# A two-pass gated attention: early loads of x, a buffer of its own, one shift matmul for two batches, a later load of Wq

### Which function is being tuned?

```python
# x: (16, 64, 64, 512) float32, K = 128
def _gn(v, G=32, eps=1e-5):            # over (h, w, channels of the group)
    g = v.reshape(B_, H_, W_, G, C_ // G)
    return ((g - mean(g)) / jnp.sqrt(var(g) + eps)).reshape(v.shape)

def block(x, Wq, bq, Mk, Mv, bv, gamma, beta):
    q = jnp.einsum('bhwc,dc->bhwd', x, Wq) + bq
    attn = jnp.einsum('bnc,kc->bnk', q.reshape(b, h * w, c), Mk)
    attn = jax.nn.softmax(attn, axis=1)                    # over the tokens
    attn = attn / (1e-9 + attn.sum(axis=2, keepdims=True)) # over k
    out = jnp.einsum('bnk,ck->bnc', attn, Mv) + bv
    mean, var = out.mean(axis=(0, 1)), out.var(axis=(0, 1))
    out = (out - mean) * jax.lax.rsqrt(var + 1e-5) * gamma + beta
    out = out.reshape(b, h, w, c) + x
    return jnp.where(out > 0, out, 0.2 * out)

result = x + block(_gn(x), ...)
```

### What does the change do?

In the second pass the loads of x tiles 12 to 15 are issued with g + 11 instead of g + 8: three steps earlier, one step behind the store of the tile that had the slot; from tile 16 on the loads are issued as before. The scaled x gets a buffer of its own, the attention's slots become 14 of their own and 8 in the stage (22 in all, as before), and GpSimd scales the first two tiles of x ahead of the batch norm's guess, without a wait for the attention's last stores; the scale of batch 0 is spread and copied in an earlier step and another bank. The matmuls and the VectorE operation for the logits' shift run for every second batch on two columns. The load of Wq is issued behind tile 7 of x instead of ahead of tile 2, and its setup matmuls run in steps 8 and 9, two channel blocks each, instead of steps 5 to 8. The last tile's y is stored in two halves.

```diff
...
-A2_MAIN = 18
-A2_SLOTS = A2_MAIN + 4
+A2_MAIN = 14
+A2_SLOTS = A2_MAIN + 8
 HL_SLOTS = 4
...
 X2_AHEAD = 8
+X2_FIRST = 11
+FIRST_LOADS = 4
 GROUP = 1
...
         T_bc = sb("T_bc", [P, 2, CC])
+        xr = sb("xr", [P, 2, 4, CC])
...
         zs = stage[:, 0, :].rearrange("p (s c n) -> p s c n", s=2, c=CM)
-        xr = stage[:, 1, :].rearrange("p (s t c) -> p s t c", s=2, t=4)
...
         gmean_p, gvar_p, dev_p, sq_p = (misc[:, 8 * i:8 * i + CH] for i in range(4))
-        lshift_p = misc[:, 32:33]
+        lshift_p = misc[:, 32:34]
         mean_p = misc[:, 40:40 + CH]
...
         attn2_loaded = [sem(f"attn2_loaded{i}") for i in range(A2_SLOTS)]
+        half_stored = sem("half_stored")
         attnT_ready = sem("attnT_ready")
...
-        def T_p(b):
+        def spread_p(b):
...
             q = n % A2_SLOTS
-            return attn2[:, q, :] if q < A2_MAIN else stage[:, 2, (q - A2_MAIN) * 4 * K:(q - A2_MAIN + 1) * 4 * K]
+            return attn2[:, q, :] if q < A2_MAIN else stage[:, 1 + (q - A2_MAIN) // 4, (q - A2_MAIN) % 4 * 4 * K:((q - A2_MAIN) % 4 + 1) * 4 * K]
...
             for i in range(1, STAGE):
-                if i == 2:
-                    sp.dma_start(WqS, Wq.rearrange("(d p) c -> p d c", p=P)).then_inc(wq_loaded, 16)
                 sp.dma_start(stage[:, i, :], x_st[i]).then_inc(x_loaded[i], 16)
...
                     sp.dma_start(stage[:, n % STAGE, :], x_st[n]).then_inc(x_loaded[n % STAGE], 16)
+                if n == SB - 1:
+                    sp.dma_start(WqS, Wq.rearrange("(d p) c -> p d c", p=P)).then_inc(wq_loaded, 16)
                 n = tile_at(s, LAG_LOGITS)
...
                     q = i % X_SLOTS
+                    if i == NS - 1:
+                        sp.wait_ge(y_ready[0], NS)
+                        sp.dma_start(y_st[i][:, 0:2 * C], ring[:, q, 0:2 * C]).then_inc(half_stored, 16)
+                        sp.wait_ge(y_ready[1], NS)
+                        sp.dma_start(y_st[i][:, 2 * C:4 * C], ring[:, q, 2 * C:4 * C]).then_inc(y_stored[q], 16)
+                        continue
                     for h in range(2):
...
                     sp.dma_start(y_st[i], ring[:, q, :]).then_inc(y_stored[q], 16)
-                for n in range(g + X2_AHEAD, g + X2_AHEAD + GROUP):
-                    if X_SLOTS <= n < NS:
+                for n in (g + X2_FIRST, g + X2_AHEAD):
+                    early = X_SLOTS <= n < X_SLOTS + FIRST_LOADS
+                    if early and n == g + X2_FIRST or X_SLOTS + FIRST_LOADS <= n < NS and n == g + X2_AHEAD:
                         q = n % X_SLOTS
...
                         sp.dma_start(attn2_slot(n), attn_dram[n]).then_inc(attn2_loaded[q], 16)
+            sp.wait_ge(half_stored, 16)
             for q in range(X_SLOTS):
...
-            pool.wait_ge(late_spilled, 16 * LATE_ATTN)
-            pool.wait_ge(gram_done, NS)
             scale_x(0)
+            scale_x(1)
             pool.wait_ge(var_b_ready, 1)
...
                                ALU.mult).then_inc(MvT2_ready, 1)
-            scale_x(1)
             add_constant(0)
...
                     setup1()
-                if 5 <= s < 5 + CH:
-                    setup2(s - 5)
+                if SB <= s < SB + 2:
+                    setup2(2 * (s - SB))
+                    setup2(2 * (s - SB) + 1)
                 if s == 10:
...
                     pe.wait_ge(chan_ready, b + 1)
-                    if b >= 1:
-                        pe.wait_ge(lbias_ready, b)
+                    if b >= 2:
+                        pe.wait_ge(lbias_ready, b // 2)
                     pe.matmul(gmean_p, gavg[:, :], chan[:, :, 0], start=True, stop=True).then_inc(gmean_ready, 1)
...
                 b = batch_at(s, 3)
-                if b is not None:
+                if b is not None and b % 2:
                     pe.wait_ge(shift_ready, b + 1)
                     for c in range(CH):
-                        mm = pe.matmul(lshift_p, AT[:, c, :], shift[:, b, c:c + 1], start=(c == 0), stop=(c == CH - 1))
+                        mm = pe.matmul(lshift_p, AT[:, c, :], shift[:, b - 1:b + 1, c], start=(c == 0), stop=(c == CH - 1))
                     mm.then_inc(lshift_ready, 1)
...
+                if s == NS + LAG_LOGITS:
+                    pe.wait_ge(rstd_ready, B)
+                    pe.wait_ge(lbias_ready, B // 2)
+                    for c in range(CM):
+                        mm = pe.transpose(spread_p(0)[:, c * P:(c + 1) * P], rstd[:, 0, CM + c:CM + c + 1].to_broadcast([P, P]),
+                                          ident[:, :])
+                    mm.then_inc(r_psum, 1)
                 n = tile_at(s, LAG_TURN)
...
                 if b == 0:
-                    pe.wait_ge(r_bc_ready, 1)
+                    pe.wait_ge(*attn_done(NS - 1))
                 else:
...
-                if b == 0:
-                    pe.wait_ge(rstd_ready, B)
-                    pe.wait_ge(*attn_done(NS - 1))
-                else:
-                    pe.wait_ge(Wc_lo_ready, b + 1)
+                pe.wait_ge(Wc_lo_ready, b + 1)
                 for c in range(CM):
-                    mm = pe.transpose(aux_b[:, CC + c * P:CC + (c + 1) * P], rstd[:, b, CM + c:CM + c + 1].to_broadcast([P, P]),
+                    mm = pe.transpose(spread_p(b)[:, c * P:(c + 1) * P], rstd[:, b, CM + c:CM + c + 1].to_broadcast([P, P]),
                                       ident[:, :])
...
                 for c in range(CM):
-                    mm = pe.transpose(T_p(b)[:, c * P:(c + 1) * P], Tcol[:, b, CM + c:CM + c + 1].to_broadcast([P, P]),
+                    mm = pe.transpose(spread_p(b)[:, c * P:(c + 1) * P], Tcol[:, b, CM + c:CM + c + 1].to_broadcast([P, P]),
                                       ident[:, :])
...
-            spread_scale(0)
             turn_attn(0)
...
+                if s == NS + LAG_LOGITS:
+                    act.wait_ge(logits_ready, NS)
+                    act.wait_ge(r_psum, 1)
+                    act.activation(r_bc[:, 0, :], spread_p(0), ACT.Copy).then_inc(r_bc_ready, 1)
                 n = tile_at(s, LAG_XSPLIT)
...
                     act.wait_ge(xr_scaled, SB * (b - 1))
-                if b == 0:
-                    act.wait_ge(logits_ready, NS)
-                act.activation(r_bc[:, b % 2, :], aux_b[:, CC:2 * CC], ACT.Copy).then_inc(r_bc_ready, 1)
+                act.activation(r_bc[:, b % 2, :], spread_p(b), ACT.Copy).then_inc(r_bc_ready, 1)
...
                     act.wait_ge(xr_ready, SB * (b - 1))
-                act.activation(T_bc[:, b % 2, :], T_p(b), ACT.Copy).then_inc(T_bc_ready, 1)
+                act.activation(T_bc[:, b % 2, :], spread_p(b), ACT.Copy).then_inc(T_bc_ready, 1)
...
-            copy_scale(0)
             act.wait_ge(turned, NS)
...
                     dve.wait_ge(nmax_ready, SB * (b + 1))
-                    dve.wait_ge(lbias_ready, b + 1)
+                    dve.wait_ge(lbias_ready, b // 2 + 1)
                     dve.tensor_scalar(nmax_b[:, b % 2, :], nmax[:, b % 2, :], lbias[:, b % 2:b % 2 + 1], None, ALU.subtract,
...
                 b = batch_at(s, 3)
-                if b is not None:
-                    dve.wait_ge(lshift_ready, b + 1)
-                    dve.tensor_tensor(lbias[:, b % 2:b % 2 + 1], bias0[:, :], lshift_p, ALU.subtract).then_inc(lbias_ready, 1)
+                if b is not None and b % 2:
+                    dve.wait_ge(lshift_ready, b // 2 + 1)
+                    dve.tensor_tensor(lbias[:, :], bias0[:, :].to_broadcast([P, 2]), lshift_p, ALU.subtract).then_inc(lbias_ready, 1)
...
```

### What does the profiler show before the change?

The page is one execution under the profiler, slowest core; times in us unless marked ns, Lnnn a source line. Parts: engine busy times, 40 slices in busy tenths (PEclk is TensorE's granted clock), DMA queues, the critical chain, the costliest instruction groups (busy, mean ns, idle before and its releaser), DMA issues.

```text
span 1520.6 us, 27318 instructions
## 1 busy us (share of the span) xinstructions
PE 1455.3 (96%) x9619; PEld 1233.8 (81%) x9619; DVE 1239.7 (82%) x2276; ACT 1033.5 (68%) x1665; POOL 1275.3 (84%) x726
## 2 busy tenths in 40 slices
PE   6899999999999999999998999999999999999996
PEld 6677777778777787777677999999888888888895
DVE  5678888888888888888776888888888878888785
ACT  4678877888778887788664666666555555555564
POOL 0469999989999899999866999998888888888895
PEclk9999999999999999999999999999999999999998
DMA  9656666666666666665587999999999999999996
GB/s 345 222 208 226 224 216 229 219 225 221 218 231 218 227 216 222 228 219 205 191 286 248 367 423 423 422 422 423 423 423 423 423 423 423 423 423 421 424 424 276
DMA packets 98278, 473.38 MB, mean 311 GB/s; under 512 B 10320, under 2 KB 16992, under 8 KB 48992
## 3 DMA queue, kind: packets, MB, share of 16 engines
q1 hardware_dynamic: 98144, 471.65, 79.6%
HBM read 303.83 MB, written 167.77 MB: 310 GB/s over the span
## 4 chain that ended last, share of the span: by engine, by line
PE 62%; SPq 24%; DMA 7%; DVE 2%; issue 1%; POOL 1%; ACT 1%; POOLq 0%; DVEq 0%; ACTq 0%
PE ps L585 14%; PE ps L554 14%; PE ps L592 12%; SPq L385 9%; SPq L390 8%; SPq L395 6%; DMA out_dram<-ring 5%; PE ps L618 4%; PE ps L610 4%; PE ps L711 2%; PE ps L699 2%; DMA ring<-in_x_dram 1%; PE ps L721 1%; PE ps L723 1%; PE ps L722 1%
## 5 line engine op out<-in xcount | busy, mean ns | idle before, releaser
L480 POOL TENSOR_TENSOR stage<-ring,r_bc 128x1024 f32<-128x1024 f32 x128 | 307.0, 2398 | 84.5 <-DMA ring<-in_x_dram 48.8
L1029 DVE BATCH_NORM_STATS2 bnst<-ring 128x6 f32<-128x512 f32 x512 | 316.2, 680 | 52.9 <-ACT ring L796 52.4
L488 POOL TENSOR_TENSOR stage<-stage,T_bc 128x1024 f32<-128x1024 f32 x128 | 306.5, 2395 | 12.6 <-ACT T_bc L872 1.7
L448 POOL TENSOR_TENSOR x_hl<-ring,x_hl 128x1024 fp32r<-128x1024 f32 x123 | 292.6, 2379 | 27.2 <-ACT x_hl L851 27.2
L1136 DVE TENSOR_TENSOR ring<-ps,ring 128x1024 f32<-128x1024 f32 x256 | 300.6, 1215 | 3.5 <-ACT ps L893 1.4
L893 ACT ACTIVATE ps<-ps 128x512 f32<-128x512 f32 x256 | 149.0, 582 | 196.6 <-DVE ps L1130 196.4
L796 ACT ACTIVATE ring<-ps 128x1024 f32<-128x1024 f32 x256 | 248.2, 1021 | 49.7 <-PE ps L554 48.1
L1130 DVE TENSOR_TENSOR ps<-ps,stage 128x512 f32<-128x512 f32 x256 | 177.2, 697 | 116.0 <-POOL stage L488 62.7
L554 PE MATMUL ps<-ident,stage 128*128 128x128 f32 x2048 | 249.7, 276 | 11.2 <-DMA stage<-in_x_dram 8.9
L592 PE MATMUL ps<-x_hl,A_hl 128*128 128x512 f32 x768 | 249.4, 460 | 3.8 <-POOL A_hl L463 3.8
L887 ACT ACTIVATE stage<-ps,Tcol,rstd 128x512 f32<-128x512 f32 x256 | 188.4, 782 | 85.8 <-PE ps L723 85.7
(11 more groups left out here) (140 smaller groups left out, 2652.0 us busy)
## 6 DMA issues: line engine op xcount, KB each, us to landing
stage<-in_x_dram SPq DMA_DIRECT2D x128, 1024.0 KB, 5.0
ring<-in_x_dram SPq DMA_DIRECT2D x128, 1024.0 KB, 21.7
out_dram<-ring SPq DMA_DIRECT2D x128, 1024.0 KB, 21.7
attn_spill<-attn SPq DMA_DIRECT2D x117, 256.0 KB, 2.2
attn<-attn_spill SPq DMA_DIRECT2D x108, 256.0 KB, 20.4
stage<-attn_spill SPq DMA_DIRECT2D x20, 256.0 KB, 20.4
attn_spill<-stage SPq DMA_DIRECT2D x11, 256.0 KB, 4.0
ring<-in_L_conv_Wq_dram SPq DMA_DIRECT2D x1, 1024.0 KB, 8.4
```

The source lines that it names most:

```text
L448: pool.tensor_tensor(x_hl[:, n % 3, 1, :, :].rearrange("p c n -> p (c n)"), ring[:, n % X_SLOTS, (CH - XSPLIT) * ST:CH * ST], x_hl[:, n % ...
L480: pool.tensor_tensor(xr[:, i % 2, :, :], xt, r_bc[:, b % 2, :].unsqueeze(1).to_broadcast([P, 4, CC]), ALU.mult).then_inc(xr_scaled, 1)
L488: pool.tensor_tensor(xr[:, i % 2, :, :], xr[:, i % 2, :, :], T_bc[:, b % 2, :].unsqueeze(1).to_broadcast([P, 4, CC]), ALU.add).then_inc(xr ...
L1029: ins = dve.bn_stats(bnst[:, s // SB % 2, c, s % SB, :], ring[:, s % X_SLOTS, c * ST:(c + 1) * ST])
```

### How fast was the old version?

| | us |
|---|---|
| median of 3 runs | 1520.48 (1520.15 to 1524.84) |
| the profiled execution | 1522.34, span 1520.6 |
| TensorE busy | 1455.3 (96%) |
| TensorE busy in 60 to 80 us of the span | 20.00 of 20.00, granted clock 1.00 |
| GpSimd, VectorE, ScalarE busy | 1275.3, 1239.7, 1033.5 |
| DMA | 473.38 MB, mean 311 GB/s |

### Faster or slower?

New time over old: 0.9933, so faster.

The changed kernel takes 1511.16 us (median of 5, 1509.59 to 1512.25) against 1520.15 us (1519.54 to 1524.84) of the kernel before in the same runs, a ratio of 0.9933 with a 95% interval of 0.9916 to 0.9949. It is 9.0 us faster by the medians and 10 us (7.8 to 12.8) by the ratio, where some 17 us had been forecast, and its median is 1.2 us above the upper end of the stated range. The profiled executions are 1522.34 and 1510.93 us, 11.4 us apart; that of before was 2.2 us above its median.

A forecast was written before the change was run, and what follows sets the result against it. TensorE was taken to bound the first pass and the DMA engines the second, from about 850 us. Five terms, 7.6 + 2.5 + 3.5 + 2 + 2 = 17.6 us, gave about 1503 us, range 1498 to 1510.

The forecast's parts named there:

- The shift matmuls: First pass, TensorE: eight of sixteen sets of logits' shift matmuls go, at 0.95 us each, 7.6 us won.
- if another engine takes over the pace: First pass: named doubt about the 7.6 us from the shift matmuls, should TensorE no longer set the pace; no size given.
- Wq and the third tile: Start: the third tile of x no longer queues behind Wq, for which TensorE waited 2.63 us; counted as 2.5 us.
- the setup matmuls only move: Start: Wq's setup matmuls only change place, a little nearer the first weights; part of the 2.5 us term.
- Between the passes: Between the passes: GpSimd's guess 1.6 us sooner, bn_o 2.1 us shorter with scaling of x before it; about 3.5 us.
- The early loads: Second pass: four early loads fill DMA room of about 4.3 us in 830 to 850 us, some idleness returns; 2 us.
- the feared full step at each: Second pass: each early load waits 4.8 us in SyncE's queue and holds stores, 19 us lost, about 1522 us; slower 0.01.
- The last store in halves: End: DMA share 0.27 in the last 11 us for one whole store; half leaves some 2.5 us sooner, 2 us won.

### Why the direction was right and the size nearly twice too large

The kernel became 9.0 us faster (1520.15 to 1511.16 us, ratio 0.9933, 0.9916 to 0.9949), where five terms had been added up to 17.6 us. The measured gain is made up of about 3.5 us from the logits' shift for two batches (alone: 3.5 us, 1.7 to 5.3), about 4 us from scaling x ahead of the batch norm's guess (alone: 4.0 us, 2.1 to 5.6), 1.6 us from the four early loads of x, some 1 us (not told from zero) from Wq's later load, and nothing from the store in halves. Half of the shortfall, the largest part, is the shift matmuls': they came off an engine whose neighbours were nearly as late, and 0.49 us per pair of batches were gained where 0.95 had been counted.

- **The shift matmuls, forecast 7.6 us: 3.5 us alone (1.7 to 5.3), and 3.4 us in the trace from the third tile on. This is the step that failed most.** The prediction took eight times 0.95 us off TensorE because TensorE was busy all the time, and did not ask how far behind the other engines were. The doubt was named ("if another engine takes over the pace") and not counted. The first of the eight sets, batch 0's, stands where TensorE is idle anyway and brought nothing; the other seven brought 0.49 us each. In a batch without the shift matmuls one tile is 0.8 us shorter, and one two tiles on is 0.4 us longer: GpSimd's low part (A_hl) of the scaled weights, which had been ready 0.26 us early, is now what TensorE waits for. With that operation put ahead of GpSimd's split of x (its operation of 2.36 us on a tile of x) the wait moved, and little was won in these batches (94.27 us for two of them instead of 94.32): VectorE's small product wsum, of two SBUF operands, stood for up to 1.82 us until GpSimd's split of x ended, and held back the maxima, the exponentials and a PSUM bank. With one of its operands in PSUM as well, wsum took 0.15 us, the longer periods were gone, two batches took 94.03 us instead of 94.81, and the kernel with the shift for two batches, the new order and wsum from PSUM took 1513.19 us against 1521.83 of the kernel before. 1.6 us of that come from the new order in the first batch alone, where it shortens a wait for A_hl. So of the 4.2 us missing, 2.1 were there, behind GpSimd and VectorE; the other 2.1 never were: 0.95 for batch 0's set, and seven times 0.17, as a set whose row is 0.95 us long costs a pair of batches 0.78.
- **Wq and the third tile, forecast 2.5 us: 1.2 us alone (-0.6 to 3.2), which rules out neither zero nor the forecast.** The third tile indeed no longer waits 2.63 us. But the DMA engines were busy at a share of 0.88 in 20 to 40 us before as after, so the same bytes wait elsewhere: the eighth tile 1.98 us, Wq's matmuls 0.68 us. And the step that "the setup matmuls only move" failed: from batch 0's scale to the first logits it takes 6.25 us with them in steps 8 and 9, and 4.66 us with them in steps 5 to 8, so 1.6 us are lost again. The step was mis-sized by taking one wait on the path as the path. The profiled pair showed 4.1 us up to the third tile's logits, but 3.0 of them were the clock, as a kernel with the shift for two batches alone shows, which left Wq where it was and had a clock of 1.00 up to there: it reached that point at 57.75 us, the kernel before at 60.76 and the changed kernel at 56.68. In the kernel before the third tile's turn took 3.35 us instead of 1.94, with a granted clock of 0.91 in 0 to 20 us, and from the first tile's logits to the second's it took 8.59 us instead of 6.95, with 0.91 in 40 to 60 us. The 1.1 us left are no safe size either: with Wq moved and nothing else that point came at 58.35 us.
- **Between the passes, forecast 3.5 us: 3.8 to 3.9 us.** Right in mechanism and size: GpSimd's guess for the batch norm follows its input (var_b) 1.6 us sooner, and VectorE's four-column product bn_o takes 0.15 us instead of 2.30, as GpSimd no longer scales x beside it. The DMA engines bound what follows, and the end moved by as much: with this part alone the kernel was 4.0 us faster (2.1 to 5.6), 3.8 of them in this stretch of its profile.
- **The early loads, forecast 2 us: 1.6 us, and 2.8 us without the other parts.** Right: room before 850 us is filled, and a hole of about 1 us in 10 comes back behind it. Why less is left beside the other parts no run here shows. SyncE waited 2.4 us for a slot's store at one of these loads and 1.0 us at another; the feared full step at each did not come, and no store was late by it.
- **The last store in halves, forecast 2 us: nothing.** From VectorE's last operation to the end it takes 10.1 us with one store, and 10.2 with halves. The prediction read the low DMA share at the end as one store's own transfer, which half a store would shorten. But in the last 5 to 6 us the DMA engines are busy at a sixteenth and move 25 to 29 GB/s, a sixteenth of their 423, and the last four stores land 2.4 us apart, each 9 us or more after its issue: one engine of 16 works off what it is behind while the others stand idle, and both halves have their share on it. Why one engine falls behind no run here shows.
- **Not forecast:** from the last batch's statistics to the last Gram matmul the changed kernel took 1.5 us more in its profile. In 780 to 790 us its granted clock was 0.88, and eight Gram matmuls took 2.07 us instead of 1.14. With the scaling of x early alone that stretch was as before (68.11 against 68.13 us). It was 69.90 us with the shift for two batches alone (clock 0.88 in 740 to 750 us), 71.06 us with the weights first on GpSimd as well (0.76 in 780 to 790 us), and 67.85 us with wsum from PSUM on top of both (1.00). So the clock falls without the early spread too; what decides whether it falls, and how often it does in other executions, no run here shows.

### What carries over to other kernels?

Before work is taken off the engine that is busy all the time, look in the same steps at how early each of its inputs is ready: a saving larger than the smallest lead may be cut. Here the lead was 0.26 us, the saving 0.8, and 0.49 were left. Take the size of the saving from the period of a tile (0.78 us here) and not from the length of the row (0.95), and leave out a place where the engine is idle anyway. A small VectorE operation on the path whose operands both lie in SBUF should not stand beside a long GpSimd operation; an operand in PSUM freed it here (0.15 us instead of up to 1.82). Size a store or load at the very end by a trace's window in the last microseconds, and not by its bytes.

### What did the runs show of the hardware that was not expected?

- A VectorE product of 8 columns took 0.15 us with one operand in PSUM, and up to 1.82 us with both in SBUF, ending within 0.04 us of a GpSimd operation of 2.36 us; the shortest of the same products with both operands in SBUF took 0.15 us too. The Trainium skill says in "GPSIMD Engine Reference", section Specifications, that GpSimd's SBUF interfaces are shared with VectorE, with contention for VectorE instructions "in a 2-port perf mode or with two SBUF inputs". The runs here agree: 1.82 against 0.15 us.
- In the last 5 us of the kernel before and of those after it the DMA engines moved 25 to 29 GB/s at a mean share of 0.06 to 0.07, as much as one engine of 16, and the last four stores landed 2.4 us apart. The Trainium skill names specific DMA engines in "Perfetto Trace Analysis", section What "DMA-bound" means, as one of the things that a DMA-bound kernel may be bound on; the end of this one agrees, with that share.
- The clock of TensorE at the start, up to 60 us, was 0.91 or less in one or two stretches of 20 us in the profiles of three kernels and 1.00 in those of three others with the same start. Between two such profiles the third tile's logits were 3.0 us apart (60.76 and 57.75 us), and the spread of the times of one kernel (1518.44 to 1525.66 us for before, 24 runs) is 7.2 us, four fifths of the effect of the whole change.
